# Two-layer attention, recurrence and expert kernel: gates carried in the sorted rows, experts' output scaled on its way out of PSUM

## The edit

Both gates of a token now travel in its sorted row, as the first gate and the difference of the second from it; rows grow from 130 to 132 floats. When a tile's rows are in, VectorE works out for each row whether it is a second choice and picks its gate, besides its destination. The experts' output is multiplied by that gate as it leaves PSUM, by ScalarE in layer 0 and by VectorE in layer 1. The weighing by ScalarE is gone; VectorE and GpSimd each add one choice of a whole chunk by one plain addition. In the router the gates are worked out before the slots instead of after them. In `expert_rows` the rows are ordered by partition, then tile, then choice, so that what a partition reads back for a chunk is contiguous.

```diff
--- before.py
+++ after.py
@@ -48,7 +48,7 @@
 PAIR = 2 * P
 PAIR_TILES = TOPK * TOKENS // PAIR + EXPERTS - 1
 SUB_TILES = 2 * PAIR_TILES
-ROW = D + 2
+ROW = D + 4
 SKIP = float(1 << 20)
 BIG = 3.0e38
 LORA_RANK = 16
@@ -79,7 +79,7 @@
     c[:, C_PRIO:C_IOTA] = EXPERTS - np.arange(EXPERTS)
     c[:, C_IOTA:C_HEAD] = np.arange(SLOT_TILES)
     c[:, C_HEAD:C_TOK2] = np.arange(P)[:, None] // 32 == np.arange(HPG)[None]
-    c[:, C_TOK2:C_PART] = 2 * (np.arange(TT)[None] * P + np.arange(P)[:, None])
+    c[:, C_TOK2:C_PART] = 2 * (np.arange(P)[:, None] * TT + np.arange(TT)[None])
     c[:, C_PART:] = np.arange(SUB_TILES)[None] * P + np.arange(P)[:, None]
     return c
 
@@ -118,7 +118,6 @@
         ident_b = keep("ident_b", [P], BF16)
         mask_b = keep("mask_b", [P], BF16)
         ones_b = keep("ones_b", [P], BF16)
-        gate_wt = keep("gate_wt", [TOPK, TT])
         slot_i = keep("slot_i", [TOPK, TT], I32)
         tile_expert = keep("tile_expert", [SLOT_TILES], I32)
         wo_sb = keep("wo_sb", [D])
@@ -137,6 +136,8 @@
         rnn_bias = keep("rnn_bias", [3 * RC])
         rnn_bh = keep("rnn_bh", [RC])
         destf = keep("destf", [OUTS], I32)
+        second = keep("second", [OUTS])
+        slot_gate = keep("slot_gate", [OUTS])
         negm = keep("negm", [HPG, TPB])
         negh = keep("negh", [HPG, TPB], F32R)
         mall = keep("mall", [HPG, TPB])
@@ -222,11 +223,11 @@
         gg = at("gg", Z + 72704 + 16384, [2, CHUNK])
         lgT = at("lgT", Z + 72704, [4, CHUNK])
         V2s = at("V2s", Z + 125952, [EXPERTS * FC * D])
-        b1t = at("b1t", Z + 109632, [EXPERTS * FC])
+        b1t = at("b1t", Z + 109696, [EXPERTS * FC])
 
         px = at("px", Z + 93184, [4, 2, ROW])
-        pact = at("pact", Z + 97344, [2, FC, PAIR])
-        pyo = at("pyo", Z + 105536, [OUTS, D])
+        pact = at("pact", Z + 97408, [2, FC, PAIR])
+        pyo = at("pyo", Z + 105600, [OUTS, D])
         praw = [at(f"praw{i}", Z + 142336 + 2048 * i, [FF]) for i in range(3)]
         pwh = at("pwh", Z + 148480, [2, FF], F32R)
         pwl = at("pwl", Z + 152576, [2, FF], F32R)
@@ -454,7 +455,7 @@
 
             for c in range(OUTS):
                 sp.wait_ge(sem(f"row_out_{c}"), slot_uses(l + 1, c))
-            v = yc[l].rearrange("(i p k) d -> p i k d", p=P, k=TOPK)
+            v = yc[l].rearrange("(p i k) d -> p i k d", p=P, k=TOPK)
             for c in range(NCH):
                 sp.dma_start(yback[l][:, TPC * c:TPC * (c + 1)], v[:, TPC * c:TPC * (c + 1)]).then_inc(
                     sem(f"back_{c}"), 16)
@@ -609,6 +610,22 @@
                                               cst[:, C_RMASK:C_PRIO], cnt[:].rearrange("p e i -> p (e i)"),
                                               0.0, ALU.mult, ALU.add))
             nc.vector.tensor_copy(small[:, 0, :], run[:, :, TT - 1]).then_inc(sem(f"count_ready{l}"), 1)
+            if l == 0:
+                v.wait_ge(sem("gate_exp0"), 1)
+                done(nc.vector.tensor_scalar(z, q1, 1.0, None, ALU.add))
+                done(nc.vector.reciprocal(rows[:, :, D + 2], z))
+                done(nc.vector.tensor_tensor(w, q1, rows[:, :, D + 2], ALU.mult))
+            else:
+                v.wait_ge(sem("gate_exp1"), 2)
+                done(nc.vector.tensor_reduce(z, lg[:], AX, ALU.add))
+                done(nc.vector.reciprocal(q0, z))
+                done(nc.vector.tensor_tensor(q1, q1, q0, ALU.mult))
+                done(nc.vector.tensor_tensor(z, q0, q1, ALU.add))
+                done(nc.vector.tensor_scalar(z, z, 1e-9, None, ALU.add))
+                done(nc.vector.reciprocal(w, z))
+                done(nc.vector.tensor_tensor(rows[:, :, D + 2], q0, w, ALU.mult))
+                done(nc.vector.tensor_tensor(w, q1, w, ALU.mult))
+            nc.vector.tensor_tensor(rows[:, :, D + 3], w, rows[:, :, D + 2], ALU.subtract)
             v.wait_ge(sem(f"count_sums{l}"), 1)
             done(nc.vector.tensor_copy(small[:, 1, :], psum[:, 7, 0:EXPERTS]))
             size, bits, tiles = ((P, 7, SLOT_TILES), (PAIR, 8, PAIR_TILES))[l]
@@ -643,22 +660,6 @@
                 clamped.then_inc(sem("experts_ready"), 1)
                 v.wait_ge(sem("experts_ready"), 1)
 
-            if l == 0:
-                v.wait_ge(sem("gate_exp0"), 1)
-                done(nc.vector.tensor_scalar(z, q1, 1.0, None, ALU.add))
-                done(nc.vector.reciprocal(gate_wt[:, 0, :], z))
-                done(nc.vector.tensor_tensor(gate_wt[:, 1, :], q1, gate_wt[:, 0, :], ALU.mult))
-            else:
-                v.wait_ge(sem("gate_exp1"), 2)
-                done(nc.vector.tensor_reduce(z, lg[:], AX, ALU.add))
-                done(nc.vector.reciprocal(q0, z))
-                done(nc.vector.tensor_tensor(q1, q1, q0, ALU.mult))
-                done(nc.vector.tensor_tensor(z, q0, q1, ALU.add))
-                done(nc.vector.tensor_scalar(z, z, 1e-9, None, ALU.add))
-                done(nc.vector.reciprocal(w, z))
-                done(nc.vector.tensor_tensor(gate_wt[:, 0, :], q0, w, ALU.mult))
-                done(nc.vector.tensor_tensor(gate_wt[:, 1, :], q1, w, ALU.mult))
-
         LOOP_FROM = 16
         LOOP_TURNS = (SLOT_TILES - LOOP_FROM) // 8
 
@@ -700,9 +701,14 @@
                         v.wait_ge(sem(f"row_out_{c}"), count if dyn is None else dyn * 2 + count)
                     slot_id = cst[:, C_PART + s:C_PART + s + 1] if dyn is None else \
                         cst[:, bass.ds(dyn + (C_PART + s), 1)]
-                    nc.vector.tensor_scalar(destf[:, c:c + 1], slot_id, b.xg[:, c % 8, D + 1:D + 2],
-                                            b.xg[:, c % 8, D:D + 1], ALU.not_equal, ALU.add).then_inc(
-                                                sem("dest_ready0"), 1)
+                    meta = b.xg[:, c % 8, D:ROW]
+                    nc.vector.tensor_scalar(second[:, c:c + 1], slot_id, meta[:, 1:2], None,
+                                            ALU.not_equal).then_inc(sem("second_known0"), 1)
+                    nc.vector.tensor_scalar(destf[:, c:c + 1], slot_id, meta[:, 1:2], meta[:, 0:1],
+                                            ALU.not_equal, ALU.add)
+                    w("second_known0", s + 1)
+                    nc.vector.tensor_scalar(slot_gate[:, c:c + 1], second[:, c:c + 1], meta[:, 3:4],
+                                            meta[:, 2:3], ALU.mult, ALU.add).then_inc(sem("dest_ready0"), 1)
             mixture_steps(v, step)
 
         def pair_vector(v):
@@ -721,9 +727,16 @@
                     for u in (2 * s, 2 * s + 1):
                         if u >= OUTS:
                             v.wait_ge(sem(f"row_out_{u % OUTS}"), 16 * (u // OUTS) + slot_uses(1, u % OUTS))
-                        nc.vector.tensor_scalar(destf[:, u % OUTS:u % OUTS + 1], cst[:, C_PART + u:C_PART + u + 1],
-                                                px[:, s % 4, u % 2, D + 1:D + 2], px[:, s % 4, u % 2, D:D + 1],
-                                                ALU.not_equal, ALU.add).then_inc(sem("dest_ready1"), 1)
+                    o, meta = 2 * s % OUTS, px[:, s % 4, :, D:ROW]
+                    nc.vector.tensor_tensor(second[:, o:o + 2], cst[:, C_PART + 2 * s:C_PART + 2 * s + 2],
+                                            meta[:, :, 1], ALU.not_equal).then_inc(sem("second_known1"), 1)
+                    v.wait_ge(sem("second_known1"), 2 * s + 1)
+                    nc.vector.tensor_tensor(destf[:, o:o + 2], second[:, o:o + 2], meta[:, :, 0], ALU.add)
+                    nc.vector.tensor_tensor(slot_gate[:, o:o + 2], second[:, o:o + 2], meta[:, :, 3],
+                                            ALU.mult).then_inc(sem("second_known1"), 1)
+                    v.wait_ge(sem("second_known1"), 2 * s + 2)
+                    nc.vector.tensor_tensor(slot_gate[:, o:o + 2], slot_gate[:, o:o + 2], meta[:, :, 2],
+                                            ALU.add).then_inc(sem("dest_ready1"), 2)
                 if s >= 2:
                     t = s - 2
                     v.wait_ge(sem("py_ready"), t + 1)
@@ -731,17 +744,18 @@
                     for u in (2 * t, 2 * t + 1):
                         if u >= OUTS:
                             v.wait_ge(sem(f"row_out_{u % OUTS}"), 16 * (u // OUTS) + slot_uses(1, u % OUTS))
-                    nc.vector.tensor_copy(pyo[:, o:o + 2, :],
-                                          psum[:, 5 + t % 2, 0:2 * D].rearrange("p (a d) -> p a d", a=2)).then_inc(
-                                              sem("pyo_ready"), 1)
+                    v.wait_ge(sem("dest_ready1"), 2 * t + 2)
+                    for k in range(2):
+                        last = nc.vector.tensor_scalar(pyo[:, o + k, :], psum[:, 5 + t % 2, k * D:(k + 1) * D],
+                                                       slot_gate[:, o + k:o + k + 1], None, ALU.mult)
+                    last.then_inc(sem("pyo_ready"), 1)
 
         def first_choice_vector(v, l, c):
 
             v.wait_ge(sem(f"back_{c}"), 16 * (l + 1))
```

(30 more changed lines are left out.)

## The program it belongs to

```python
xn = layernorm(x)
x = x + attention(xn) + moe0(xn)     # 16 heads, causal; silu(h) * g experts, softmax over the two best logits
xn = layernorm(x)
x = x + rnn(xn) + moe1(xn)           # gated recurrence by scan; gelu experts with biases
# moe: out[t] = gate0[t] * expert(i0[t])(xn[t]) + gate1[t] * expert(i1[t])(xn[t])
# moe1: probs = softmax(logits); gates = top_p / (sum(top_p) + 1e-9)
```

## The kernel as it stood

| | |
|---|---|
| time, median of 3 runs | 1235.48 us (1235.18 to 1236.34) |
| profiled execution: its time, span of its trace | 1244.88 us, 1242.7 us |
| busy share of the span | PE 84%, VectorE (DVE) 60%, ScalarE (ACT) 62%, GpSimd (POOL) 41% |
| granted TensorE clock, mean | 0.938 |
| layer 0's expert loop | about 700 to 911 us |
| layer 0's combination, norm and router of layer 1 | 911 to 975 us |
| layer 1's scatter, recurrence beside it | 975 to 1060 us |
| layer 1's expert loop | 1060 to 1213 us |
| last combination and output | 1213 to 1243 us |

### One profiled run, no edit

How to read it: one execution, slowest core, us unless ns; L and a number is a source line. 1 busy time by engine, 2 the same in 40 slices (tenths; PEclk the granted TensorE clock), 3 DMA queues, 4 the chain that set the end, 5 groups by cost and what they waited for, 6 DMA issues and landing times.

```text
span 1242.7 us, 25307 instructions
## 1 busy us (share of the span) xinstructions
PE 1045.0 (84%) x6717; PEld 739.9 (60%) x6718; DVE 740.6 (60%) x1659; ACT 770.0 (62%) x1787; POOL 507.3 (41%) x922
## 2 busy tenths in 40 slices
PE   4648889999999999999997899999925683799990
PEld 3524445555555555555543788888823463799990
DVE  7757567666676776666763544434458891455545
ACT  3425767788787877887875455555536450566653
POOL 2038773333323323332324033333331477366663
PEclk9879999999999999999998999999976797899995
DMA  9941110000000000000012311111161111455526
GB/s 200 174 61 43 36 39 4 2 0 0 0 0 0 0 0 0 0 0 0 1 34 103 99 48 44 43 47 43 32 190 36 54 52 52 125 141 140 141 75 203
DMA packets 77048, 70.18 MB, mean 56 GB/s; under 512 B 8428, under 2 KB 63480, under 8 KB 76982
## 3 DMA queue, kind: packets, MB, share of 16 engines
q1 hardware_dynamic: 67462, 52.09, 17.8%
q0 software_dynamic: 8864, 16.94, 4.1%
q10 hardware_dynamic: 656, 0.34, 0.1%
HBM read 40.40 MB, written 30.31 MB: 57 GB/s over the span
## 4 chain that ended last, share of the span: by engine, by line
PE 66%; POOL 11%; ACT 6%; DMA 5%; issue 5%; DVE 4%; SPq 2%; ACTq 0%; POOLq 0%
PE psum L1473 11%; PE psum L1454 10%; PE psum L1414 10%; POOL sorted_rows L1596 8%; PE psum L1358 6%; PE psum L1315 5%; PE psum L1230 3%; PE psum L1437 3%; DMA bias_rows<-bias_p 3%; PE psum L1232 3%; PE psum L1231 3%; ACT pT L1139 2%; PE psum L1304 2%; ACT kz L1107 2%; PE psum L1417 2%
## 5 line engine op out<-in xcount | busy, mean ns | idle before, releaser
L810 DVE TENSOR_REDUCE mpart<-psum 128x4 f32<-128x512 f32 x576 | 364.0, 686 | 181.7 <-PE psum L1417 104.2
L1139 ACT ACTIVATE pT<-psum 128x512 f32<-128x512 f32 (+3 forms) x768 | 338.5, 500 | 132.4 <-PE psum L1473 125.2
L1473 PE MATMUL psum<-qm,kz 128*128 128x512 f32 (+2 forms) x768 | 289.5, 406 | 9.6 <-ACT pT L1139 8.6
L1680 POOL TENSOR_SCALAR_AFFINE_SELECT pT<-pT 128x128 f32<-128x128 f32 x512 | 150.3, 304 | 338.8 <-ACT pT L1139 333.3
L1414 PE MATMUL psum<-kz,qs 128*128 128x512 f32 x576 | 236.3, 425 | 20.0 <-ACT qs L1110 17.3
L1473 PEld LDWEIGHTS psum<-qm,kz 128*128 128x128 f32 x768 | 140.4, 191 | 75.9 <-ACT pT L1139 58.2
L1454 PE MATMUL psum<-pT,Vs 128*32 128x512 f32 (+3 forms) x1536 | 164.5, 500 | 16.6 <-POOL pT L1680 16.5
L1414 PEld LDWEIGHTS psum<-kz,qs 128*128 128x128 f32 x576 | 107.8, 189 | 116.7 <-DVE mpart L810 80.3
L1596 POOL DMA_INDIRECT sorted_rows<-rows,slot_i x128 | 126.2, 986 | 81.8 <-issue 36.2
L1618 POOL DMA_INDIRECT expert_rows<-yo,destf x71 | 68.9, 970 | 159.4 <-ACT yo L1012 154.2
L1628 POOL DMA_INDIRECT expert_rows<-pyo,destf x78 | 92.8, 1189 | 62.3 <-DVE pyo L734 47.7
(11 more groups left out here) (218 smaller groups left out, 1774.1 us busy)
## 6 DMA issues: line engine op xcount, KB each, us to landing
praw<-in_w SPq DMA_DIRECT2D x39, 256.0 KB
yback<-expert_rows SPq DMA_DIRECT2D x16, 512.0 KB, 7.4
sorted_rows<-pad_rows SPq DMA_DIRECT2D x1, 5070.0 KB, 59.2
px<-sorted_rows SPq DMA_DIRECT2D x39, 130.0 KB, 3.1
sorted_rows<-pad_rows SPq DMA_DIRECT2D x1, 4615.0 KB, 29.9
xg<-sorted_rows SPq DMA_DIRECT2D x71, 65.0 KB, 1.8
wst<-in_W SPq DMA_DIRECT2D x4, 1024.0 KB, 6.6
xres<-in_x SPq DMA_DIRECT2D x4, 512.0 KB, 8.5
```

The lines of the kernel that those rows point to most:

```text
L810: nc.vector.reduce_max(mpart[:, :, i, jt], psum[:, bank, :].rearrange("p (j k) -> p j k", j=HPG), AX).then_inc(sem("ring_vec"), 1)
L1139: nc.scalar.activation(pT[:, (g % 4) * HPG + j, 0:width], psum[:, bank, skip:skip + width], ACT.Exp, scale=HD ** -0.5).then_inc(sem("exp_d ...
L1473: nc.tensor.matmul(psum[:, 4 + (NB * n + u) % SCORES, 0:width + skip], kz[n % 2][:, j, jt * P:(jt + 1) * P], qm[n % 2][:, q0 - skip:q0 + w ...
L1680: nc.gpsimd.affine_select(out=blk, in_=blk, compare_op=ALU.is_ge, fill=0.0, base=0, pattern=[[1, P]], channel_multiplier=-1).then_inc(sem( ...
```

## A guess before measuring

TensorE was taken to pace both expert loops, with the changes on the path around the combination: 0.2 + 0.6 + 1.4 - 3.5 - 3 = -4.3 us, giving 1231.2 us, range 1227.0 to 1236.0.

## Timing with the edit

New time over old: 0.9906, so faster.

| | before | after |
|---|---|---|
| median | 1235.33 us (1234.45 to 1236.34, 4 runs) | 1224.19 us (1223.21 to 1226.74, 4 runs) |
| ratio | | 0.9906, 95% interval 0.9893 to 0.9918 |
| profiled execution: time, span of its trace | 1244.88 us, 1242.7 us | 1224.54 us, 1222.8 us |
| granted TensorE clock, mean | 0.938 | 0.943 |

The kernel became 11.1 us faster, more than twice the forecast. The two traces differ by 19.9 us, because the profiled execution of the kernel before was 9.55 us slower than its median, while that of the kernel after stands at its median (1224.54 us).

What follows compares the result with a forecast made beforehand.

Steps and rivals of the forecast that it cites:

- The padding: Start of attention: its bias transfer queues behind padding rows, which grow from 520 to 528 bytes; about +0.6 us.
- The expert loops: Both expert loops: TensorE sets the pace, VectorE's additions fit its waits; only the last pair's two scaled evictions count, +0.2 us.
- The rival that saw TensorE starved: Expert loops: extra VectorE operations delay TensorE's operands, 0.1 us in each of 110 tiles, about 1242 us; slower given 0.10.
- The router: Layer 1's router: the gate block moves ahead, a wait hides about 1 us of its 2.4; +1.4 us before the scatter.
- Between the layers: Combination between layers: one addition per chunk replaces four, no scaling by ScalarE, arrival of chunks limits; -3.5 us.
- The end: Final additions: VectorE and GpSimd seem to exclude each other; a chunk goes from 2.05 to 1.5 to 1.95 us; -3 us.

## Afterwards

### Why the prediction was wrong

The main cause of the gain is the length of the sorted rows in bytes. With rows of 528 instead of 520 bytes and nothing else changed but the place of three buffers, the old kernel took 1230.1 instead of 1237.3 us on the same chip, ratio 0.9940 (0.9918 to 0.9963). Attention's first operation waits for a small bias transfer, which is queued behind the transfers that fill the sorted rows with padding; with 528 bytes these landed sooner and the wait was gone. The rest, the gates applied on the way out of PSUM and the plain additions, was worth about 4 us (an estimate: 0.9906 for the whole change by 0.9940 is 0.9966).

- **The padding, forecast +0.6 us, measured -7.2 us: the step that failed.** It was priced by bytes: 1.5% more bytes, 1.5% more time. In the trace the padding was in place 38.8 us after the issue of its second transfer, layer 1's, instead of 59.2, at 275 instead of 177 GB/s in the same stretch. The gain follows one particular length and not more bytes: with rows of 536 bytes the changed kernel wrote at 210 GB/s and took 1232.9 us. The forecast knew that attention waits for a small bias transfer behind this padding (37 us on the chain), so it had the right place on the path and the wrong sign. The Trainium skill, "DMA: Bandwidth & Descriptors", section "Specifications", gives 512 bytes as the least transfer for line rate. All three lengths are above it, and 520, 528 and 536 bytes ran at 177, 275 and 210 GB/s (520 bytes at 208 in a second trace); here the measurement decides.
- **The start in the two traces.** The gain in the profiled executions, 15.4 us, is not the typical one. Rows of 520 bytes landed after 59.2 us in one trace and after 50.5 in another (with the bias transfer issued ahead of the padding). With 528 bytes landing took 38.8 to 39.3 us in three traces, and in the trace of the changed kernel the chain at the start ran through VectorE's router. The kernel before spread over 8.7 us in 21 runs; that the padding does this is not shown, as the granted clock goes along with it (0.943 in the fastest run, 0.932 in the slowest).
- **The expert loops, forecast +0.2 us: nearly free.** From its first tile to its last row scatter layer 0's loop took 212.36 instead of 211.67 us, and layer 1's loop 155.46 instead of 155.07, though VectorE has two more one-column operations in each tile of layer 0. Its idle time ahead of its product there fell only from 63.6 to 58.1 us. The rival that saw TensorE starved, at 0.1 us in each tile, did not come about.
- **The router, forecast +1.4 us: +1.26 in the traces.** The gates are now worked out ahead of the slots; they fill VectorE's wait for the counts and outlast it.
- **Between the layers, forecast -3.5 us: -2.5 us** from the last row scatter to the routing counts in these two traces. VectorE's additions went from 12.9 to 6.5 us of its time, but GpSimd's now fall beside VectorE's norm, where two operations of 0.17 us took 0.99 and 1.19 us, twice each; before, one did, with 0.99 us twice.
- **The end, forecast -3 us: -3.73 us.** GpSimd's additions now follow each other without a gap, 1.66 us a chunk instead of 2.05, inside the 1.5 to 1.95 that was forecast. The forecast supposed that the two engines exclude each other in these additions; they overlap in part, as 0.69 us for VectorE's alone and 1.26 for GpSimd's alone make 1.95. One plain addition for each choice and chunk made the gain: with the old order of the expert rows, where the read-back is not contiguous, it was still 19.57 us from last scatter to last addition, against 18.86 with the new and 22.59 before.
- **The sum.** Without the padding the forecast was -4.9 us. The changed kernel with slowly padded rows of 536 bytes gave 0.9966 (0.9947 to 0.9986), 4.5 us by the medians; its padding landed after 53.1 us, between the 59.2 and 50.5 of the two traces with 520 bytes. The part that was costed from measured operations held, within about 1 us in each term; the part that was priced in proportion to bytes was larger than all the rest and had the other sign. That the kernel became faster was forecast for a reason that held, but most of the gain came from a term that was counted as a loss.

Not tried: a length that is a multiple of 32 or 64 bytes, rows of 520 bytes started on other addresses, and a first scatter that waits for its own layer's padding alone. That 16 bytes are the unit is what three lengths agree with, and not more; why 520 and 536 bytes are slow stays open.

### What to carry to other kernels

When a change alters the length of many equal pieces that a transfer writes, look at what divides the new length and not only at its size; a row that is padded to a rounder length can be cheaper than the shorter one (528 bytes here against 520). Look for what queues behind a bulk transfer that nobody needs yet: here a 6 KB bias held back the whole attention. Moving that one waiter away helps only as far as no second one waits for the same transfer: with the bias issued first, 3.0 of the 7.2 us came, as layer 0's row scatter waited for layer 1's padding too.

### What the hardware showed that was not expected

- Padding written to DRAM, the same SBUF row of each partition over and over: 520 bytes at 177 and 208 GB/s (two traces, the same stretch), 536 bytes at 210, 528 bytes at 275 GB/s, with the DMA engines equally busy (1.26, 1.27, 1.26 and 1.23 of the profile's share). The typical packet is not slower: the medians were 40 and 35, 34 and 36 ns in this order. The slow lengths lose by slow packets among quick ones: 29% and 18%, 18% and 0.1% took more than 60 ns.
- VectorE and GpSimd, both adding two SBUF tensors, slow each other: VectorE's addition of 128x512 took 0.69 us alone and 1.55 beside GpSimd's, GpSimd's 1.26 and 1.60. The Trainium skill, "GPSIMD Engine Reference", section "1. Specifications", states that GpSimd's SBUF interfaces are shared with VectorE, with contention when VectorE reads two SBUF inputs; this trace agrees.
